# Requests for x and the W_proj octets reordered with a third place, and W_proj folded in halves beside three blocks of proj

### Which function is being tuned?

```python
# layer 0: x -> LN(x + LN(scan(x @ W_in.T) @ W_out.T + b_out)), x is (2, 8192, 1024)
s = s * decay + B_p * xt          # the scan over the sequence; y = C_p * s
x = layernorm(x + layernorm(y @ W_out.T + b_out) * gamma + beta)

# fake quantization, per tensor, then a LoRA term of rank 16
scale = max(abs(W)) / 127
Wq = clip(round(W / scale), -128, 127) * scale
h = x @ Wq_fc.T + b_fc + 2 * (x @ A_fc.T) @ B_fc.T          # W_fc (4096, 1024)
h = gelu(h)
h = h @ Wq_proj.T + b_proj + 2 * (h @ A_proj.T) @ B_proj.T  # W_proj (1024, 4096)
return layernorm(x + h)
```

### What was edited?

Six things are changed together:

- on GpSimd's queue the first 512 KB of W_in go ahead of the first tile of x, and W_in comes in five pieces (512 KB twice, then 1 MB) where it came in four;
- on SyncE's queue x of blocks 0 and 1 and the broadcasts of beta and gamma go ahead of octet 4 of W_fc; on GpSimd the first rstd goes ahead of the memset of `la`;
- the octets of W_proj for the maximum use a place more (`rawp4`, in ybuf 2 and 3), in another order, and the rows of W_proj that are read again are asked for later and put in other places;
- W_proj is folded in halves of 512 columns (`pH`, one PSUM bank each) where it was 1,024, and three blocks of proj (0, 1, 2) run beside it where there were two;
- the results of the first four blocks have four places (`AS`, `aplace`) where they had two;
- the layer norms, squares, casts and transposes of blocks 8 to 11 are placed later.

The diff, cut to its core:

```diff
-PLACES = [10, 11, 8, 9, 6, 7, 0, 1, 3, 2, 5, 4, 10, 11, 8, 9, 6, 7, 10, 11]
+PLACES = [6, 7, 0, 1, 3, 10, 11, 8, 9, 2, 5, 4, 6, 7, 10, 11, 8, 9, 5, 4]
-PORD = [(7, 1), (6, 1), (5, 1), (4, 0), (3, 1), (2, 0), (1, 1), (0, 0)]
+PORD = [(7, 1), (6, 4), (5, 1), (4, 4), (0, 0), (3, 1), (2, 4), (1, 1)]
+        rawp.append(gat("rawp4", [128, 4, D], F32, ybuf[2]))
-        pH = lambda i: pF[:, 1024 * (i % 2):1024 * (i % 2) + 1024]
+        pH = lambda h: pF[:, 512 * h:512 * h + 512]
+        pR = lambda b: pF[:, 1024:2048] if b == 2 else pO[b if b < 2 else (b - 3) % 2]
+        AS = [0, 1, 2, 3] + [0, 1] * 6
+        aplace = lnr[:2] + [gat(f"a{2 + i}", [128, D], F32, ybuf[3], 4096 * i) for i in range(2)]
...
                 # load_p, on SyncE's queue
+                    elif s == 4:
+                        q.wait_ge(e_full, 2 * len(EORD))
+                        q.wait_ge(d_sp[4], 16)
+                        q.wait_ge(d_sp[5], 16)
+                        q.wait_ge(l_zb, 6)
...
                 q.wait_ge(f_full, 24)
-                load_q(4)
-                q.dma_start(out=gbc[:], in_=gam.broadcast_to([128, D])).then_inc(d_gb, 16)
-                q.dma_start(out=bbc[:], in_=bet.broadcast_to([128, D])).then_inc(d_gb, 16)
                 q.wait_ge(c_bsp, 1)
                 load_x(0)
                 load_x(1)
+                q.dma_start(out=bbc[:], in_=bet.broadcast_to([128, D])).then_inc(d_gb, 16)
+                q.dma_start(out=gbc[:], in_=gam.broadcast_to([128, D])).then_inc(d_gb, 16)
+                load_q(4)
...
                 load_p(0)
-                load_again(12)
-                load_again(13)
                 load_p(1)
-                q.wait_ge(d_sp[4], 16)
-                q.wait_ge(l_zb, 6)
-                q.wait_ge(d_sp[5], 16)
-                load_again(14)
-                load_again(15)
                 spill(6)
                 load_p(2)
                 spill(7)
                 load_p(3)
+                load_p(4)
                 q.wait_ge(l_add, NHALF)
-                load_again(16)
-                load_again(17)
-                load_p(4)
-                load_again(18)
-                load_again(19)
-                load_p(5)
-                q.wait_ge(t_full, NHALF)
-                load_again(20)
-                load_p(6)
+                load_again(12)
+                load_again(13)
+                load_p(5)
+                load_p(6)
+                load_again(14)
+                q.wait_ge(l_xb, NHALF)
+                load_again(15)
+                q.wait_ge(t_full, NHALF)
+                load_again(16)
+                load_p(7)
                 ...
                 load_a(0)
                 load_a(1)
-                load_p(7)
+                for i in range(17, 21):
+                    load_again(i)
...
                 # GpSimd
+                load_win(0)
                 load_tile(-1)
-                for i in range(4):
+                for i in range(1, 5):
...
                 add_beta(1)
+                rstd1(0)
                 g.wait_ge(s_scan, WG)
                 g.memset(la[:], 0.0).then_inc(c_la, 1)
-                rstd1(0)
...
                 # TensorE
                 fc_group(0, 7, 1)
+                fc_group(0, 7, 2)
                 maxima(1)
-                fc_group(0, 7, 2)
                 fc_group(0, 7, 3)
-                fold_pj(0)
-                fold_pj(1)
-                r_wait(0)
-                r_wait(1)
+                fold_pj(0, 0)
+                fold_pj(0, 1)
+                for b in range(3):
+                    r_wait(b)
                 for m in range(NFCH):
-                    t.wait_ge(h_free, m + 1)
-                    if m + 2 < NFCH:
-                        fold_pj(m + 2)
-                    for b in range(2):
-                        for h in range(2):
+                    for h in range(2):
+                        t.wait_ge(h_free, 2 * m + h + 1)
+                        if m + 1 < NFCH:
+                            fold_pj(m + 1, h)
+                        for b in range(3):
                             mm = proj_mm(b, h, m, m == 0, m == NFCH - 1)
-                proj(2)
                 proj(3)
                 for p in range(8):
                     fc(1, p)
-                    if p in (0, 1, 3, 5):
-                        trans({0: 8, 1: 9, 3: 10, 5: 11}[p])
-                for b in range(4, 8):
+                    if p in (2, 4, 6):
+                        trans(7 + p // 2)
+                proj(4)
+                trans(11)
+                for b in range(5, 8):
                     proj(b)
...
                 # VectorE
+                def fold_pj(i, h):
+                    if h == 0:
+                        v.wait_ge(s_p1, 32 + i + 1)
+                    v.wait_ge(h_full, 2 * i + h + 1)
+                    if 0 < 2 * i + h <= 24:
+                        v.wait_ge(h_free, 2 * i + h)
+                    elif i == 24:
+                        v.wait_ge(h_free, 44)
+                    v.scalar_tensor_tensor(pdst(i)[:, 512 * h:512 * h + 512], praw(i)[:, 512 * h:512 * h + 512], MAGIC,
+                                           pH(h), ALU.subtract, ALU.add).then_inc(h_free, 1)
...
                 final(0)
                 final(1)
+                final(2)
                 ln(8)
-                final(2)
+                final(3)
                 ln(9)
-                final(3)
```

More of the change, by code:

```diff
@@ L170, in build_nc @@
         d_x = [sm("d_x0"), sm("d_x1"), sm("d_x2")]
-        d_win = [sm(f"d_win{i}") for i in range(4)]
+        d_win = [sm(f"d_win{i}") for i in range(5)]
         d_wout = sm("d_wout")
@@ L183, in build_nc @@
         d_bp = sm("d_bp")
-        d_a = [sm(f"d_a{i}") for i in range(2)]
-        d_out = [sm(f"d_out{i}") for i in range(2)]
+        d_a = [sm(f"d_a{i}") for i in range(4)]
+        d_out = [sm(f"d_out{i}") for i in range(4)]
         c_b = sm("c_b")
@@ L262, in build_nc @@
         xsl = lambda b: xplace[XS[b]]
+        AS = [0, 1, 2, 3] + [0, 1] * 6
+        as_nth = lambda b: AS[:b].count(AS[b])
+        aplace = lnr[:2] + [gat(f"a{2 + i}", [128, D], F32, ybuf[3], 4096 * i) for i in range(2)]
+        asl = lambda b: aplace[AS[b]]
         esl = lambda j: lnr[2 + j % 2]
@@ L325, in load_again @@
                         prev = max(c for c in AGAIN if c < i and AGAIN[c][0] == place)
-                        q.wait_ge(h_free, prev + 1)
+                        q.wait_ge(h_free, 2 * prev + 2)
+                    elif place >= 8:
+                        q.wait_ge(s_amax, 30)
                     q.dma_start(out=praw(i), in_=wpjP[i // 4][:, (i % 4) * D:(i % 4 + 1) * D]
@@ L330, in load_a @@
                 def load_a(b):
-                    if b >= 2:
-                        q.wait_ge(d_out[b % 2], 16 * (b // 2))
+                    if b in (2, 3):
+                        q.wait_ge(h_free, 2 * (25 + b))
+                    elif b >= 2:
+                        q.wait_ge(d_out[AS[b]], 16 * as_nth(b))
                     if b >= NHALF:
                         q.wait_ge(d_sp[xs_no(b)], 16 * (xs_nth(b) + 1))
-                    q.dma_start(out=lnr[b % 2][:], in_=aspill[b]).then_inc(d_a[b % 2], 16)
+                    q.dma_start(out=asl(b)[:], in_=aspill[b]).then_inc(d_a[AS[b]], 16)
                 def store(b):
                     q.wait_ge(e_out, b + 1)
-                    q.dma_start(out=yout[128 * b:128 * b + 128, :], in_=lnr[b % 2][:]).then_inc(d_out[b % 2], 16)
-                q.wait_ge(d_win[3], 16)
+                    q.dma_start(out=yout[128 * b:128 * b + 128, :], in_=asl(b)[:]).then_inc(d_out[AS[b]], 16)
+                q.wait_ge(d_win[4], 16)
                 load_q(0)
@@ L426, in _ @@
                     load_again(i)
-                q.wait_ge(h_free, 30)
+                q.wait_ge(h_free, 2 * 26)
                 load_x(8)
                 load_x(9)
-                q.wait_ge(h_free, 24)
+                load_a(2)
+                load_a(3)
+                q.wait_ge(h_free, 2 * NFCH)
                 load_o(8)
-                q.wait_ge(h_full, NFCH)
+                q.wait_ge(h_full, 2 * NFCH)
                 q.dma_start(out=gbc2[:], in_=gam.broadcast_to([128, D])).then_inc(d_gb2, 16)
@@ L436, in _ @@
                 store(0)
-                load_a(2)
+                load_a(4)
                 store(1)
-                load_a(3)
+                load_a(5)
+                store(2)
                 spill(8)
                 load_o(9)
-                store(2)
+                store(3)
                 load_x(10)
-                load_a(4)
                 spill(9)
                 load_o(10)
-                store(3)
                 load_x(11)
-                load_a(5)
                 for b in (10, 11):
@@ L471, in _ @@
                     q.dma_start(out=yout[128 * NB - 128:128 * NB, 512 * h:512 * h + 512],
-                                in_=lnr[(NB - 1) % 2][:, 512 * h:512 * h + 512]).then_inc(d_out[(NB - 1) % 2], 16)
```

(95 more changed lines are left out.)

19 lines of the change are left out of this document (6 added, 13 removed).

### What does the profiler show before the change?

How to read it: one execution, slowest core, us unless ns; L and a number is a source line. 1 busy time by engine, 2 the same in 40 slices (tenths; PEclk the granted TensorE clock), 3 DMA queues, 4 the chain that set the end, 5 groups by cost and what they waited for, 6 DMA issues and landing times.

```text
span 707.0 us, 8671 instructions; the slowest of 8 cores (694.4 to 707.0 us)
## 1 busy us (share of the span) xinstructions
PE 631.0 (89%) x2857; PEld 281.2 (40%) x2914; DVE 343.3 (49%) x387; ACT 284.1 (40%) x353; POOL 162.8 (23%) x186
## 2 busy tenths in 40 slices
PE   1899897998867993998999999997999999999996
PEld 0334343443323441333444444442444444444442
DVE  0759995986875973897783002332330322000232
ACT  1346652477856831981146620013662002442000
POOL 4400004264010000400763701323320222200130
PEclk9989998999888996999999999998999999999999
DMA  8999999665479995157454101122230122000111
GB/s 130 187 262 279 224 255 331 247 204 197 165 219 304 333 302 208 62 179 238 150 178 170 69 1 61 59 86 93 100 110 1 59 89 90 1 1 1 60 60 59
DMA packets 20353, 102.97 MB, mean 146 GB/s; under 512 B 2643, under 2 KB 2771, under 8 KB 17366
## 3 DMA queue, kind: packets, MB, share of 16 engines
q1 hardware_dynamic: 18582, 91.94, 38.3%
q0 software_dynamic: 1728, 10.49, 9.1%
HBM read 91.93 MB, written 20.97 MB: 160 GB/s over the span
## 4 chain that ended last, share of the span: by engine, by line
PE 59%; DMA 17%; DVE 11%; issue 7%; ACT 3%; POOL 2%; DVEq 0%; SPq 0%; POOLq 0%; ACTq 0%
PE pO L749 27%; PE pF L733 24%; DMA lnr<-xtok 6%; DMA rawp<-wpjP 5%; DMA xr<-xTt 4%; PE pF L642 4%; DVE samax L1058 2%; DVE wpj L1112 2%; ACT rre L918 1%; DVE samax L1051 1%; DVE lnr L1152 1%; DVE wfc L1103 1%; PE pF L666 1%; PE pO L700 1%; DMA rre<-wpjP 1%
## 5 line engine op out<-in xcount | busy, mean ns | idle before, releaser
L733 PE MATMUL pF<-ybuf,wfc 128*128 128x512 bf16 x1002 | 236.1, 392 | 5.7 <-ACT G L930 4.5
L749 PE MATMUL pO<-wpj,G 128*128 128x512 bf16 x1005 | 225.9, 379 | 3.8 <-DVE wpj L1112 1.6
L930 ACT ACTIVATE G<-pF,sv,sscal 128x512 bf16<-128x512 f32 x128 | 99.0, 775 | 219.6 <-PE pF L733 216.0
L733 PEld LDWEIGHTS pF<-ybuf,wfc 128*128 128x128 bf16 x1024 | 102.4, 100 | 132.1 <-issue 19.6
L749 PEld LDWEIGHTS pO<-wpj,G 128*128 128x128 bf16 x1024 | 99.7, 98 | 124.2 <-issue 4.2
L1169 DVE SCALAR_TENSOR_TENSOR lnr<-pO,sscal,lnr 128x1024 f32<-128x1024 f32 x15 | 19.2, 1283 | 200.3 <-PE pO L749 191.1
L642 PE MATMUL pF<-xr,win 128*128 128x512 bf16 x314 | 74.9, 399 | 23.3 <-DMA win<-winE 15.8
L642 PEld LDWEIGHTS pF<-xr,win 128*128 128x128 bf16 x320 | 32.1, 101 | 65.6 <-issue 32.2
L517 POOL TENSOR_TENSOR lnr<-lnr,bbc 128x1024 f32<-128x1024 f32 x14 | 32.8, 2347 | 67.7 <-DMA lnr<-xtok 67.7
L1034 DVE TENSOR_TENSOR_SCAN srb<-decay,carry,ub 128x512 f32<-128x512 f32 x32 | 41.0, 1281 | 10.8 <-ACT ub L865 7.6
L1058 DVE TENSOR_REDUCE samax<-rawp 128x1 f32<-128x2048 f32 x16 | 36.3, 2280 | 19.4 <-DMA rawp<-wpjP 19.4
(11 more groups left out here) (97 smaller groups left out, 458.7 us busy)
## 6 DMA issues: line engine op xcount, KB each, us to landing
rawp<-wpjP SPq DMA_DIRECT2D x9, 2048.0 KB, 12.4
rawq<-wfcQ SPq DMA_DIRECT2D x8, 2048.0 KB, 31.2
rre<-wpjP SPq DMA_DIRECT2D x16, 512.0 KB, 6.6
lnr<-aspill SPq DMA_DIRECT2D x16, 512.0 KB, 3.2
yout<-lnr SPq DMA_DIRECT2D x15, 512.0 KB, 2.7
lnr<-xtok SPq DMA_DIRECT2D x14, 512.0 KB, 4.4
aspill<-lnr SPq DMA_DIRECT2D x14, 512.0 KB, 4.7
xr<-xTt POOLq DMA_DIRECT2D x5, 1024.0 KB, 28.0
```

The lines of the kernel that those rows point to most:

```text
L733: mm = t.matmul(fb(n), qdst(q)[:, k, 128 * m:128 * m + 128], ybuf[tt][:, k, :], start=(k == 0), stop=(k == NCH - 1))
L749: return t.matmul(pO[b % 2][:, 512 * h:512 * h + 512], G[:, gslot(m), 128 * (b % 4):128 * (b % 4) + 128], pdst(m)[:, 512 * h:512 * h + 512 ...
L930: s.activation(G[:, p, :], fb(n), AF.Gelu, bias=col(C_BFC, m), scale=sscal[:, 1:2]).then_inc(f_free, 1)
```

### How long did it take before?

| what | before |
|---|---|
| median time, us | 710.15 |
| profiled execution, its time, us | 708.54 |
| span of the slowest core (of 8: 694.4 to 707.0), us | 707.0 |
| PE busy | 631.0 us, 89% |
| DVE busy | 343.3 us, 49% |
| ACT busy | 284.1 us, 40% |
| POOL busy | 162.8 us, 23% |
| chain that ended last | PE 59%, DMA 17%, DVE 11%, issue 7%, ACT 3%, POOL 2% |

### What was predicted before the run?

The prediction took TensorE's waits for others before the steady stretch of fc and proj as what could be gained, the rest being TensorE's own. Gains of 5 + 14 + 3 = 22 us off 710.15 gave 688 us, range 680 to 700.

### What happened to the run time?

New time over old: 0.966, so faster.

| what | before | after |
|---|---|---|
| median time, us | 709.72 | 685.91 (684.32 to 686.61) |
| ratio of the times, with its 95% interval | | 0.966 (0.963 to 0.969) |
| span of the slowest core, us | 707.0 | 683.8 |
| fastest to slowest core, us | 694.4 to 707.0 | 676.7 to 683.8 |
| PE busy, us | 631.0 | 625.8 |

What follows compares the result with a forecast made beforehand.

Steps and rivals of the forecast that it cites:

- 5 + 14 + 3 = 22 us: Gains from x asked for earlier, VectorE's octet waits and the W_proj fold, off 710.15 us.
- 14 us to VectorE's waits for octets: At the maximum over W_proj, the 19.4 us of waits shrink to some 5, about 14 us gained.
- the last octet would keep some 5 us open: At the W_proj maximum, the last octet is asked for only after the sixth's reduction; some 5 us of wait remain.
- some 7 us: Transfer time claimed for the last octet of W_proj, 2 MB, before the second maximum.
- four rows fewer ahead of the last octet: On the queue before the W_proj maximum, four rows of 512 KB leave ahead of the last octet; part of 14 us.
- I count 5 us: At the first layer norm, x going ahead of octet 4 and two broadcasts, with la's memset off the chain, gains 5 us.
- octets 6 and 7 come barely in time: With x requested earlier, these W_fc octets arrive barely in time, so the first gain is counted as 5 us.
- 75 to 72, 3 us: In the W_proj fold until 358, three blocks in the loop make the stage TensorE's alone, gaining 3 us.
- The rest, from 358 on, is TensorE's and unchanged: After the fold, from 358 us to the end, TensorE sets the time and nothing changes.
- The way to slower: Late layer norms stall ScalarE in fc of tile 1, a waiting row holds the last octet: 715 us; slower 0.03.
- The halved first piece of W_in gave nothing: At the kernel's start, halving the first weight piece gains nothing, as the next tile of x is awaited either way.

Runs made afterwards that it cites:

- the two left out of the ratios: Two later runs of the kernel before that fell in a slower state of the chip, one die at a lower clock; no times given.
- the run meant to shorten the gap: Changed kernel with transfers behind the last octet for the maximum asked for only once that octet has landed; 687.12 us, ratio 0.964.

### Why the prediction came out right in the sum, and where its terms were wrong

The prediction was 688 us as a sum of three gains, 5 + 14 + 3 = 22 us; the kernel took 685.9, 24 us less than before. The sum held, but only one of the three terms did, and a fourth that it did not have made up for the other two. That is luck: with that fourth taken out (the order of two steps on GpSimd put back) the kernel took 694.1 us, 16 less than before where 22 were forecast.

**The main cause: the third place for the octets of W_proj.** The prediction gave 14 us to VectorE's waits for octets, 19.4 less 5 for the last one. Measured over all cores, that wait went from 18.3 to 5.5 us, and the stretch from the first fold of W_fc to the second maximum over W_proj from 107.1 to 94.3, 12.8 us. With two places and the old order of the octets put back and nothing else the kernel took 702.0 us, 16 more, and the wait was 21.6 us. The step that the last octet would keep some 5 us open was right too: it is asked for only when the sixth octet is reduced, takes 9.9 to 11.5 us to land ("some 7 us" forecast), and VectorE has 5.4 us of work left in that time (on core 0 from 245.6 to 251.0). The prediction's second reason for this term, four rows fewer ahead of the last octet, was wrong where it was tested: with two places, rows asked for late made that stretch 2.7 us longer than rows asked for early (110.3 for 107.5), as three of them then stood right ahead of the last octet. With three places it was not tested.

**x ahead of octet 4: the step "I count 5 us" failed.** The first layer norm came 5.0 us earlier, as said, and the first fold of W_fc 1.1 us later, which is within the scatter between profiles. With x put back behind the octet the kernel took 686.5 us, no difference. The prediction took the first wait of a chain for the chain. Behind it stood a second one that did not move: a spill asked for at 107.8 us, behind 4 MB of octets 6 and 7, lands 20.65 us later, ScalarE and TensorE wait for it, and the next x is asked for at 132.3 us, where it was 131.3 (130.6 both times in the mean of the cores). The prediction saw that octets 6 and 7 come barely in time, and asked only whether they were late themselves, not what stood behind them.

**Three blocks beside the fold: "75 to 72, 3 us" failed; the stretch from the first fold of W_proj to tile 1 is 75.2 for 74.9.** The rates were right: 1.72 us a row for TensorE's eight matmuls (1.75 forecast), and 1.41 for the two halves on VectorE (1.4). What the term missed is the clock. TensorE stands idle for some 5 us before the maximum (4.2 to 5.8 on the eight cores), and its granted clock is 0.50 (1.2 GHz) when the loop begins on five cores; on the other three it had come back to 1.00 and fell to 0.50 again within the loop's first microseconds. A matmul then takes 0.427 us for 0.216. Over the first 8 us of the loop that lost 2.6 us, in the mean of the cores (1.7 to 3.3). Before the change there was such a gap too, a longer one, but 16 matmuls of fc stood between it and the fold, over which the slow clock cost 2.1 us in the mean; it was 1.00 on every core when the loop began, and VectorE set the loop's pace in any case. One of those two groups of fc now runs ahead of the maximum; this brings 2.1 us before the fold (8.5 to 6.4) and hands the slow clock on to the loop. TensorE's rows between the maximum and the fold, before and after:

```profile
275.29 6.22 PE L733 MATMUL pF<-ybuf,wfc 128*128 128x512 bf16 x16
262.47 3.62 PE L757 MATMUL pF<-ybuf,wfc 128*128 128x512 bf16 x8
```

It is not the length of the gap that differs: with two places for the octets TensorE's gap was 8.1 to 14.0 us, against 9.9 to 11.8 before the change, but only eight matmuls stood behind it, and the first 8 us of the loop lost 2.2 us where they had lost nothing. No run puts the second group back, so that its move is the cause is read from the traces and not tested. From the second maximum to tile 1 the gain is therefore 1.8 us, for 3 forecast. With two blocks in the halves the stretch from the first fold to tile 1 took 79.3 us: the third block is worth 4.1 us, and it is spent on the halves (1.41 us a row for 1.325, some 2.8 us) and, for what is left, on the clock as far as the traces tell. The Trainium skill, TensorE: Matmul & The Clock Gate, section Wait — 56ns, not 53.3ns?, states the same two paces, 426.7 and 215.7 ns for 512 columns; the trace agrees (0.427, 0.216).

**"The rest, from 358 on, is TensorE's and unchanged" failed, by 6.8 us in the kernel's favour.** From the first gelu of tile 1 to the end the cores took 347.0 us before and 340.2 after. Before, every core had one wait of 4.4 to 4.6 us in fc of tile 2, followed by the lower clock. It stood in the list of TensorE's waits of the kernel before ("PE pF L733 <- ACT G L930: 4.5, 1, 4.5") and in the slices, and was passed over as lying outside the stages on which the change was thought to act. GpSimd worked on block 9, whose load had only just been asked for, before the rstd (reciprocal standard deviation) of block 12, on which VectorE, ScalarE and TensorE hung in turn. The change swaps the two; the diff has it, but the cut of it above and the list of six things do not. With that order alone put back the kernel took 694.1 us, 8.2 more, the last stretch was 347.1 us again, and a wait of 4.5 to 5.0 us was there on every core.

In sum, means of the cores: 12.8 us from the places, 2.1 less 0.3 from the maximum to tile 1, 6.8 from GpSimd's order, less 1.1 at the first layer norms, 20.3 us. The time goes by the slowest core, and the cores lie closer together, which is the 3 us between the mean and the profiled time. Run by run, the two left out of the ratios aside, they were 8.3 to 15.8 us apart before and 7.1 to 9.9 after. What brings them together is not settled: with two places put back they were 7.1 to 8.6 apart in three runs and 15.1 in the fourth, and with the whole old loading of W_proj put back 8.6 to 10.7.

**The way to slower** named two stalls: layer norms of blocks 8 to 11 that hold ScalarE in tile 1, and the last octet held in the queue. Neither came: TensorE has no wait at all in tile 1, and the octet goes out the moment its place is free. The halved first piece of W_in gave nothing, as forecast: TensorE began at 14.6 us for 15.9 and ended the product with W_in at 97.9 for 97.7, in the mean.

What stays open is whether a full clock at the start of the fold would bring the 2.6 us; the run meant to shorten the gap did not shorten it. Why an octet of 2 MB takes some 11 us, 190 GB/s, with nothing asked for behind it, where the core moves over 300 GB/s in other stretches, is also not settled. It starts slowly: with nothing behind the octet, the slowest core moved 125 GB/s from 248 to 250 us and 186 in the next two, then 309 and 369.

### What carries over to other kernels?

A wait taken away is worth what the next wait on the same path leaves of it: follow the path to the next mark in the trace (here the next request in the queue, which did not move) before counting it. List every wait of the engine that ends last, over the whole span, and hold each against every line of the diff, also the ones that the description of the change doesn't mention; the order of two steps on the least busy engine was worth 7 us. When a change makes TensorE the pace of a loop that starts after a gap, price its first microseconds at the clock that the profile shows after the gap.

### What did the runs show of the hardware?

- After a gap of 5.8 us TensorE's granted clock was 0.50 from 262 to 274 us, in which TensorE worked, with shorter gaps, for 9.7 us of the 12. After a single wait of 4.5 us in fc of tile 2 it stayed at 0.50 to 0.53 for some 5 us of matmuls and cost some 2.3 us more.
- A 2 MB load was not slowed by 5 MB asked for behind it on the same queue: 10.5 to 12.2 us on the eight cores with nothing behind it, 9.9 to 11.5 with.
- What is asked for ahead on the same queue does delay: a 2 MB load with one of 2 MB and three of 512 KB asked for in the 9 us ahead of it took 13.8 to 19.7 us on the eight cores, where those were asked for 16 us or more ahead 9.9 to 11.5. A spill of 512 KB asked for 9 us behind two loads of 2 MB took 17.4 to 21.4 us to land, a load of 512 KB at 131 us 3.8 (no run takes the two loads away).
- Two halves of 512 columns on VectorE, from PSUM and SBUF to SBUF, took 1.41 us for 1.325 of one whole, some 0.09 us for the one instruction more.
